# Landmark stage of a fused embedding, attention and experts kernel: a new order of work on all engines, and a shorter inverse root

**Profiler page.** One profiled execution on the slowest core, in us unless ns is written; L12 is line 12 of the kernel. 1 busy time (PEld: TensorE's weight loads), 2 busy tenths in 40 slices (PEclk: granted clock), 3 DMA queues, 4 the chain that ended last, 5 costly groups with the idle time before them and its releaser, 6 DMA issues. The chain is left out here.

```text
span 1734.2 us, 38457 instructions
## 1 busy us (share of the span) xinstructions
PE 1399.7 (81%) x13448; PEld 950.8 (55%) x13448; DVE 1072.2 (62%) x3104; ACT 763.6 (44%) x1546; POOL 552.8 (32%) x577
## 2 busy tenths in 40 slices
PE   5067888888887888799997889888898977667668
PEld 3055666656655666599994545455454543333245
DVE  4758677788888776466664767677676751001035
ACT  2135455565555554355553565656656551101000
POOL 3477766577777650022201101101010000000013
PEclk9569688899999889899998999999999987888865
DMA  5022122122221210100003000100000006888823
GB/s 104 21 66 66 49 58 62 51 66 64 64 62 53 62 49 17 36 16 9 22 22 139 26 19 16 31 16 28 19 20 27 16 6 248 360 356 335 357 88 134
DMA packets 45273, 141.37 MB, mean 82 GB/s; under 512 B 9013, under 2 KB 20890, under 8 KB 40986
## 3 DMA queue, kind: packets, MB, share of 16 engines
q1 hardware_dynamic: 29426, 108.29, 17.1%
q0 software_dynamic: 14592, 31.67, 6.7%
q10 hardware_dynamic: 1176, 0.25, 0.1%
HBM read 118.89 MB, written 21.28 MB: 81 GB/s over the span
## 5 line engine op out<-in xcount | busy, mean ns | idle before, releaser
L714 PE MATMUL psum<-lm_k,lm_ql 128*128 128x512 f32 x192 | 109.4, 653 | 43.0 <-ACT lm_p L862 43.0
L671 PE MATMUL psum<-lm_hnT,late_room 96*128 96x288 f32 (+1 forms) x384 | 135.0, 517 | 9.8 <-ACT lm_hnT L784 9.8
L1866 PE MATMUL psum<-ex_w,ex_xg 64*32 64x512 f32 (+1 forms) x768 | 85.9, 587 | 45.8 <-DMA ex_w<-in_L_ffn_w 40.6
L671 PEld LDWEIGHTS psum<-lm_hnT,late_room 96*128 96x128 f32 x384 | 93.0, 250 | 40.7 <-ACT lm_hnT L784 14.2
L1905 DVE COPY ex_hT<-psum 128x768 f32<-128x768 f32 x16 | 15.3, 958 | 159.2 <-PE psum L1876 159.2
L862 ACT ACTIVATE lm_p<-psum,lm_small 128x576 f32<-128x576 f32 x96 | 71.2, 742 | 81.5 <-DVE lm_small L969 81.4
L1644 DVE TENSOR_REDUCE at_neg<-psum 128x12 f32<-128x768 f32 (+1 forms) x80 | 76.0, 951 | 39.9 <-PE psum L1358 35.0
L1898 ACT ACTIVATE ex_hs<-psum 128x768 f32<-128x768 f32 x16 | 13.0, 812 | 182.5 <-PE psum L1866 182.5
L1357 PE MATMUL psum<-at_kl,at_qb 128*128 128x512 f32 (+1 forms) x160 | 85.6, 617 | 7.4 <-DMA at_qb<-q_rows 5.1
L1533 ACT ACTIVATE at_e<-at_e 128x768 f32<-128x768 f32 (+1 forms) x80 | 67.0, 837 | 55.8 <-DVE at_e L1645 54.7
L1137 PE MATMUL psum<-pi_r,pi_q 64*64 64x80 f32 (+1 forms) x2304 | 83.9, 226 | 4.7 <-DVE pi_r L1189 4.7
(11 more groups left out here) (291 smaller groups left out, 3576.2 us busy)
## 6 DMA issues: line engine op xcount, KB each, us to landing
ex_w<-in_L_ffn_w SPq DMA_DIRECT2D x32, 2304.0 KB, 12.6
q_rows<-lm_q SPq DMA_DIRECT2D x16, 528.0 KB, 2.7
at_qb<-q_rows SPq DMA_DIRECT2D x16, 528.0 KB, 3.5
out<-h POOLq DMA_DIRECT2D x16, 384.0 KB, 2.9
attn_rows<-lm_x SPq DMA_DIRECT2D x16, 192.0 KB
pi_x_in<-attn_rows SPq DMA_DIRECT2D x16, 192.0 KB, 2.5
router_rows<-at_CT SPq DMA_DIRECT2D x16, 132.0 KB, 2.3
co_CT<-router_rows SPq DMA_DIRECT2D x16, 132.0 KB, 2.5
```

The lines of the kernel that those rows point to most:

```text
L671: last = nc.tensor.matmul(ps[:, bank(product), 0:width], c.wT[:, e, lo:lo + P], hnT[:, e, c0:c0 + width], start=(e == 0), stop=(e == 1))
L714: nc.tensor.matmul(ps[:, bank(product), 0:512], ql[:, 2 * p:2 * p + 2, :], src[:, 0:512], start=True, stop=True)
L1866: last = nc.tensor.matmul(hid[u][R32 * j:R32 * j + R32, c0:c0 + n], x, w, start=(k == 0), stop=(k == 3))
```

**Old kernel.**

| | before |
|---|---|
| median of three runs | 1737.89 us (1735.11 to 1749.91) |
| profiled execution, its own time | 1735.84 us |
| span of the profiled execution | 1734.2 us |
| mean granted TensorE clock, share of full speed | 0.872 |
| busy share of the whole span | PE 81%, VectorE (DVE) 62%, ScalarE (ACT) 44%, GpSimd (POOL) 32% |
| 400 to 450 us, inside the landmark stage | PE 40.89, DVE 44.67, ACT 29.22, POOL 35.72 us busy of 50; granted clock 0.95 |
| 200 to 250 us, inside it too | PE 45.11, DVE 38.68, ACT 25.27, POOL 33.20 us busy of 50; granted clock 0.80 |

**Reference program.**

```python
emb = word_e + seg_e + posi_e + modal_e + delay_e + age_e + npi_e   # delay_e, age_e: sin(t*w + b)
h   = (emb - mu) * rsqrt(var + 1e-12) * gamma + beta                # text rows of h
x   = layernorm(h, eps=1e-5)
q, k, v = split(pad(x) @ w_qkv.T); q = q * d**-0.5                  # 576 rows with padding
ql, kl  = means of q and k over groups of 9 rows                    # 64 landmarks
attn2 = softmax(ql @ kl.T)                                          # later inverted by iteration
out3  = softmax(ql @ k.T) @ v                                       # softmax(sim3) @ v
```

**Patch.** The order of work inside a turn is new on TensorE, ScalarE and VectorE, and so is the list of PSUM slots. On TensorE, the q0 and v projections move from before sim2 to behind the scores of the first two pairs. The 16 image rows of the transposed probabilities share one bank for four pairs, so that ScalarE copies them out in two instructions instead of six, the first behind its fifth exponential. The output sums `u` and `uT` use slots A1 and A3. The 11-step inverse roots become a logarithm and an exponential on ScalarE and three steps on VectorE. The sum of the gathered row pairs moves from GpSimd to VectorE, and the moments of the next sample's embedding move to the start of the turn. An explicit load of one ScalarE table set follows the sine. The work on TensorE is the same in amount. Of functions that are only moved or split the text leaves some out.

```diff
 LM_PRODUCTS = [("hnT0", "A0"), ("hnT1", "A1"), ("hnT2", "A2"), ("hnT3", "A3"),
-               ("k2a", "A0"), ("k2b", "A1"), ("land", "A2"), ("q1a", "A3"), ("q1b", "A0"), ("q0a", "A1"), ("q0b", "A2"),
-               ("v01", "A0"), ("v23", "A1"), ("v4", "A2"), ("sim2", "A3")]
-for _p in range(PAIRS):
-    LM_PRODUCTS += [(f"sim3_{_p}", f"S{_p % 2}"), (f"p3T_{_p}", "A1" if _p % 2 else "A3"), (f"p3I_{_p}", "A2")]
-    if _p in LM_ATTN2:
-        LM_PRODUCTS.append((LM_ATTN2[_p], "A0"))
-LM_PRODUCTS += [("u", "A0"), ("uT", "A1")]
-LM_DVE = 63
+               ("k2a", "A0"), ("k2b", "A1"), ("land", "A2"), ("q1a", "A3"), ("q1b", "A0"), ("sim2", "A1"),
+               ("sim3_0", "S0"), ("sim3_1", "S1"), ("q0a", "A2"), ("q0b", "A3"), ("v01", "A0"), ("v23", "A2"),
+               ("sim3_2", "S0"), ("p3T_0", "A1"), ("sim3_3", "S1"), ("p3T_1", "A3"), ("xT", "A0"),
+               ("sim3_4", "S0"), ("p3T_2", "A1"), ("sim3_5", "S1"), ("p3T_3", "A3"), ("p3I_0", "A2"), ("x", "A0"),
+               ("p3T_4", "A1"), ("p3T_5", "A3"), ("p3I_4", "A2"), ("u", "A1"), ("uT", "A3")]
...
             def sum_rows(b):
-                gp.wait_ge(c.gathered, b * (16 * 4 * TT) + 16 * 4 * TT)
-                nc.gpsimd.tensor_tensor(c.got[:, :, 0:2, :], c.got[:, :, 0:2, :], c.got[:, :, 2:4, :], ALU.add).then_inc(paired, 1)
                 gp.wait_ge(paired, b + 1)
-                gp.wait_ge(embedded, ONE + b)
                 nc.gpsimd.tensor_tensor(emb[:], c.got[:, :, 0, :], c.got[:, :, 1, :], ALU.add).then_inc(halfway, 1)
...
+                def turn_probs(p):
+                    te.wait_ge(exp3, ONE + b * PAIRS + (p + 1))
+                    if p % 4 == 0:
+                        S.claim(te, f"p3I_{p}", b)
+                    S.claim(te, f"p3T_{p}", b)
+                    last = nc.tensor.transpose(ps[0:NI, bank("p3I_0"), HW * (p % 4):HW * (p % 4) + HW], p3[:, p % 3, PAD:PAD + NI],
+                                               c.ident)
+                    if p in (3, 5):
+                        last.then_inc(S.full("p3I_0"), 1)
+                    if p == 4:
+                        te.wait_ge(half_squared, b + 1)
+                    for k in range(TT):
+                        c0 = PAD + NI + P * k
+                        last = nc.tensor.transpose(ps[:, bank(f"p3T_{p}"), HW * k:HW * k + HW], p3[:, p % 3, c0:c0 + P], c.ident)
+                    last.then_inc(S.full(f"p3T_{p}"), 1)
...
                 rows("q1a", 128, 0, HALF)
                 rows("q1b", 128, HALF, HALF)
-                rows("q0a", 0, PAD, N // 2)
-                rows("q0b", 0, PAD + N // 2, N // 2)
-                for k in range(TT + 1):
-                    product = ("v01", "v23", "v4")[k // 2]
-                    rows_n, c0 = (P, PAD + NI + P * k) if k < TT else (NI, PAD)
...
                 te.wait_ge(ql_ready, b + 1)
                 S.claim(te, "sim2", b)
...
                 scores(0)
                 scores(1)
-                for p in range(PAIRS):
-                    if p + 2 < PAIRS:
-                        scores(p + 2)
-                    if p == 4:
-                        S.claim(te, "x", b)
-                    if p == 5:
-                        te.wait_ge(half_squared, b + 1)
-                    turn_probs(p)
-                    if p == 1:
-                        attn2_turned()
-                    if p >= 4:
-                        attn2_squared(p - 4)
-
+                rows("q0a", 0, PAD, N // 2)
+                rows("q0b", 0, PAD + N // 2, N // 2, signal=False)
+                values("q0b", TT, N // 2).then_inc(S.full("q0b"), 1)
+                S.claim(te, "v01", b)
+                values("v01", 0, 0)
+                values("v01", 1, H).then_inc(S.full("v01"), 1)
+                S.claim(te, "v23", b)
+                values("v23", 2, 0)
+                values("v23", 3, H).then_inc(S.full("v23"), 1)
+                scores(2)
+                turn_probs(0)
+                scores(3)
+                turn_probs(1)
+                attn2_turned()
+                scores(4)
+                turn_probs(2)
+                scores(5)
+                S.claim(te, "x", b)
+                turn_probs(3)
+                attn2_squared(0)
+                turn_probs(4)
+                attn2_squared(1)
+                turn_probs(5)
...
+            def roots(w, b):
+
+                sc.wait_ge(varied[w], b + 1)
+                nc.scalar.activation(lnv[:, w, :], mv[:, w, :, 1], ACT.Ln, bias=eps[:, w:w + 1]).then_inc(logged[w], 1)
+                sc.wait_ge(logged[w], b + 1)
+                nc.scalar.activation(rstd[:, w, :], lnv[:, w, :], ACT.Exp, scale=-0.5).then_inc(rooted[w], 1)
...
+            def tables():
+                nc.scalar.preload_act_table_set("natural_log_exp_and_others")
+
+            def turn(b, following, second):
+
+                sc.wait_ge(S.full("v23"), ONE + b * S.uses["A2"])
...
+                if following:
+                    roots(0, b + 1)
                 for part, half in (("k2a", 0), ("k2b", 1)):
                     S.wait_full(sc, part, b)
                     copy(k2[:, HALF * half:HALF * half + HALF], ps[:, bank(part), 0:HALF]).then_inc(S.free(part), 1)
+                if second:
+                    rounds(b + 2)
                 S.wait_full(sc, "land", b)
                 copy(land[:], ps[:, bank("land"), 0:4 * M].rearrange("p (k m) -> p k m", k=4), 1.0 / L
                      ).then_inc(S.free("land"), 1)
@@ -837,73 +860,80 @@
...
-                for part, half in (("q0a", 0), ("q0b", 1)):
-                    S.wait_full(sc, part, b)
-                    copy(q0[:, 0, N // 2 * half:N // 2 * half + N // 2], ps[:, bank(part), 0:N // 2]).then_inc(S.free(part), 1)
-                if first:
-                    rounds(b + 2)
                 if second:
                     sines(b + 2)
-                for k, part in enumerate(("v01", "v23", "v4")):
-                    S.wait_full(sc, part, b)
-                    if k < 2:
-                        copy(v[:, 2 * k:2 * k + 2, :], ps[:, bank(part), 0:2 * H].rearrange("p (k h) -> p k h", k=2)).then_inc(S.free(part), 1)
-                    else:
-                        copy(v[0:NI, TT, :], ps[0:NI, bank(part), 0:H]).then_inc(S.free(part), 1)
+                    tables()
                 sc.wait_ge(sub2, b + 1)
                 nc.scalar.activation(w2[:], w2[:], ACT.Exp).then_inc(exp2, 1)
-                for p in range(PAIRS + 1):
-                    if p < PAIRS:
-                        sc.wait_ge(max3, b * PAIRS + (p + 1))
-
-                        if p >= 3:
-                            S.wait_full(sc, f"p3I_{p - 3}", b)
-                        src = ps[:, bank(f"sim3_{p}"):bank(f"sim3_{p}") + 2, :].rearrange("p k n -> p (k n)")[:, 0:NP]
-                        nc.scalar.activation(p3[:, p % 3, :], src, ACT.Exp, bias=small[:, 3, p:p + 1],
-                                             accum_out=small[:, 4, p:p + 1]).then_inc(exp3, 1)
-                    if p:
-                        q = p - 1
-                        S.wait_full(sc, f"p3I_{q}", b)
-                        copy(p3T[0:NI, TT, q, :], ps[0:NI, bank(f"p3I_{q}"), 0:HW]).then_inc(S.free(f"p3I_{q}"), 1)
-                        if q == 1:
-                            S.wait_full(sc, "xT", b)
-                            copy(x2T[:], ps[:, bank("xT"), 0:3 * HW].rearrange("p (k m) -> p k m", k=3)).then_inc(S.free("xT"), 1)
-                        if q == 5:
-                            squares(b)
+
+                def exps(p):
+                    sc.wait_ge(max3, b * PAIRS + (p + 1))
+
+                    if p >= 3:
+                        S.wait_full(sc, f"p3T_{p - 3}", b)
+                    src = ps[:, bank(f"sim3_{p}"):bank(f"sim3_{p}") + 2, :].rearrange("p k n -> p (k n)")[:, 0:NP]
+                    nc.scalar.activation(p3[:, p % 3, :], src, ACT.Exp, bias=small[:, 3, p:p + 1],
+                                         accum_out=small[:, 4, p:p + 1]).then_inc(exp3, 1)
+
+                def images(q, n):
+                    S.wait_full(sc, f"p3I_{q}", b)
+                    copy(p3T[0:NI, TT, q:q + n, :], ps[0:NI, bank("p3I_0"), 0:HW * n].rearrange("p (k m) -> p k m", m=HW)
+                         ).then_inc(S.free(f"p3I_{q}"), 1)
+
+                def values(part, k):
+                    S.wait_full(sc, part, b)
+                    copy(v[:, k:k + 2, :], ps[:, bank(part), 0:2 * H].rearrange("p (k h) -> p k h", k=2)).then_inc(S.free(part), 1)
+                exps(0)
+                S.wait_full(sc, "q0a", b)
+                copy(q0[:, 0, 0:N // 2], ps[:, bank("q0a"), 0:N // 2]).then_inc(S.free("q0a"), 1)
+                exps(1)
+                S.wait_full(sc, "q0b", b)
+                copy(v[0:NI, TT, :], ps[0:NI, bank("q0b"), N // 2:N // 2 + H])
+                copy(q0[:, 0, N // 2:N], ps[:, bank("q0b"), 0:N // 2]).then_inc(S.free("q0b"), 1)
+                values("v01", 0)
+                if following:
+                    roots(1, b + 1)
```

(188 more changed lines are left out.)

140 lines of the change are left out of this document (55 added, 85 removed).

**After the run.** Run time went down by 3.2%.

The changed kernel took 1685.68 us (median of four runs, 1683.26 to 1686.52) against 1736.68 us of the kernel before in the same comparison: ratio 0.9683, 95% interval 0.9639 to 0.9727.

What follows compares the result with a forecast made beforehand. TensorE was taken to bound the landmark turn: 2.7 + 1.0 - 0.7 - 0.3 = 2.7 us a turn, counted as 2.4 for imperfect overlap, 38 us over 16 turns, so 1738 - 38 = 1700 us, range 1676 to 1728 us.

Steps and rivals of the forecast that it cites:

- That TensorE bounds the turn, and that filling its waits for exponentials gives 2.7 us a turn: Landmark stage: TensorE idles only some 6 us a turn; q0 and v behind two scores remove nearly all 2.7 us.
- VectorE's shorter sequence: Landmark turn: VectorE gets lighter by some 16 small root steps and a shorter copy; no gain entered the sum.
- the 16 steps of the forecast: VectorE's inverse roots in a turn: some 16 small root steps go.
- The pair sum: VectorE: pair sum costs about 1.7 us; the copy sitting 3.46 us behind GpSimd's sum should be short again.
- The small waits on ScalarE, 1.0 us a turn: TensorE's waits for copies of E and image rows, 1.2 us a turn; grouped copies and u's other bank save 1.0.
- The wait for the queries: Before the landmark queries: next sample's embedding and short root, no longer hidden by the filler, add 0.7 us of wait.
- The moments ahead of the landmark sum: Landmark turn: moments placed before the landmark sum cost 0.3 us a turn.
- a rival for every turn: GpSimd's gathers come late for the pair sum, blocking VectorE: turns 0.6 us longer, 1748 us; slower by over 1%: 0.06.

**Why the prediction held its number and missed its mechanism.**

The forecast was 1700 us, in a range of 1676 to 1728; 1685.7 us came. The main cause of the gain is that VectorE's gapless sequence from the sum for the landmarks to the sixth and last maximum of scores, which set the turn at full clock, became 3.7 us shorter (27.76 to 24.07 us), together with the projections of q0 and v, which TensorE now does behind the first two scores as a filler and which so no longer keep this sequence waiting; the full-clock turn went from 37.08 to 33.32 us. The rest of the turn took 9.32 us before and 9.25 us after. In three other orders of the work the turn followed the stretch in the same way: 26.34 us and a turn of 35.65 us, 27.16 and 36.40, 25.68 and 34.99.

**That TensorE bounds the turn, and that filling its waits for exponentials gives 2.7 us a turn.** This step failed for every turn at full clock. With the filler move alone, in the kernel before, the kernel took 0.9999 of the time of before: the wait for exponentials (41.4 us in fifteen turns) vanished and a wait of 46.7 us for the queries, made by VectorE, came in its place. The waits on TensorE had been the shadow of VectorE's sequence, and a filler can't shorten what it does not contain. The sign was in the profile: VectorE ran without a gap over 27.8 of 37.1 us, and the turn was 37.08 us at granted clock 0.95 and at 1.00. The step holds for the seven turns before at a clock of 0.80 to 0.84: in the five of them that took 40.7 to 41.3 us VectorE stood idle 4.6 to 5.0 us for TensorE, most of it for sim2, which came behind the projections of q0 and v, and with VectorE made lighter alone (the pair sum moved) such turns still took 40.7 to 40.9 us.

**VectorE's shorter sequence.** Its lighter load was named and left out of the sum, and it is the largest part. With the filler undone in the changed kernel, its other parts alone still gave a full-clock turn of 34.98 us, 2.1 us under the 37.08 of before; the filler on top gave 1.66 us more. The parts don't add up, since each frees what the other waits for. With the 11-step roots back on VectorE its stretch grew by 3.09 us and the turn by 3.08 us, and the kernel took 1737.9 us, 0.9987 of before. With the pair sum back on GpSimd it took 1726.4 us, 0.9925 of before. By the rows of the two timelines the copy of the landmark keys gave 3.3 us, the moments that moved ahead of the landmark sum 1.8 us and the steps of the first root 1.8 us, against 1.8 us of pair sum and 0.9 us of two sums that entered. The second root, which makes up half of the 16 steps of the forecast, gave next to nothing, since its steps had stood between wide instructions. No run moves the moments alone or groups the image rows alone.

**The pair sum.** The trade, 1.75 us on VectorE against a copy held up for 3.46 us, was read rightly: moved alone in the kernel before it cut the full-clock turn by 1.43 us, though the time stayed at 1.0016 of before, with seven turns at clock 0.83 and a first turn that ended 7.5 us later. In the new order it was worth far more, because GpSimd's 3.45 us sum there holds up a four-column step (2.38 instead of 0.15 us) ahead of the queries, for which TensorE waits 46.3 us in fifteen turns, and in one of them that was looked at its granted clock fell from 1.00 to 0.50. The Trainium skill says in "SBUF — State Buffer", section "SBUF: two separate sides", that VectorE and GpSimd share a port pair as an exclusive lock, held for the whole instruction: a VectorE instruction needs it in a two-port mode, which an fp32 copy within SBUF triggers, or when it has two inputs in SBUF while GpSimd's reads SBUF. The traces agree: the held-up ones were a two-operand step, a two-operand product and a copy, and each ended within 0.3 us of a sum of GpSimd's. A four-column step with a single tensor operand was held up too, 1.39 instead of 0.17 us, in the changed kernel itself; which mode it ran in no row shows.

**The small waits on ScalarE, 1.0 us a turn.** Of this about half came. The wait for the copy of E (10.1 us in fifteen turns) is gone, but the shared bank of image rows brought one of 16.2 us where 8.7 us had been. From the end of the sixth maximum to the copy of u, where these waits lie, a turn takes 5.44 instead of 6.00 us.

**What the new order costs.** The wait for the queries, put at 0.7 us a turn, is 0.4 us (6.0 us in fifteen turns). The moments ahead of the landmark sum, put at 0.3 us, delay it by 0.9 us: the sum starts 0.99 us after the last copy of the transposed rows (hnT), which ends at 436.65 us, where it was 0.12 us before. As other work there got shorter, the way from the copy of u to the sum grew by 0.5 us only, and the same moments took 1.84 us off the stretch behind it, so the move was a gain that the forecast had booked as a cost.

**Two terms that were missing.** First, the first turn ended 14.9 us later, since VectorE stood idle 14.4 us for the second sample's gather before it had finished the first sample; with the pair sum put behind the mean shift, the kernel took 1678.1 us and half of it, 7.9 us, came back. The forecast had this wait only as a rival for every turn. It isn't the whole: the filler alone, in the kernel before, ended the first turn 7.0 us later too. Second, the clock. Before, seven of fifteen turns have a mean granted clock of 0.80 to 0.84, a mix of 1.2 and 2.4 GHz, and they took 40.2 to 41.3 us, the first 43.7; they sum to 28.7 us above turns at 37.08 us. After, two turns at 0.78 took 39.5 and 38.8 us, 11.6 us above 33.33. That is some 17 us of the 68 us that the turns lost, beside 15 x 3.75 = 56 us at full clock; the last turns, with less to do, gain 4 us less, and small differences make up the last 1 us. With the late start and 3.5 us behind the stage it makes 49.7 us.

So the number came out near by luck, by errors that cancel: 2.4 us a turn were forecast and 4.5 us came, half of the surplus paid for the late start. Why the changed kernel has fewer turns at low clock stays open. Long waits of TensorE don't explain it: with the pair sum alone moved, none was longer than 1.4 us, and seven turns still lay at 0.83. So a quarter of what the turns lost, 17 of 68 us, has no shown cause.

**What to carry to other kernels.**

Before a wait is filled, follow its releaser back: if another engine runs there without a gap, its sequence sets the turn, and the filler moves the wait to the next place. Look for the gapless stretch, count what leaves it and what enters it by the starts of its rows, since a short step between wide instructions adds less than the same step in a chain, and check whether the turn changes with TensorE's clock. A short instruction that GpSimd's long one can hold up is dangerous ahead of a value that TensorE waits for, and what is put at the head of a pipeline's first turn needs a sum of its own.

**What the runs showed of the hardware.**

Steps on four columns that each need the one before started 0.2 us apart on VectorE in a row, and added some 0.07 us each where they stood between wide instructions. Such a step (0.15 us) took 2.38 us while GpSimd added 1,536 columns in 3.45 us. At granted clock 0.83 a turn took 40.8 us whether VectorE was busy 31.1 or 29.7 us in it, while at 1.00 the same relief cut it from 37.08 to 35.65 us: which engine sets the time changes with the clock. The logarithm and the exponential of a root took 0.30 and 0.20 us on ScalarE with no table load between them, and the turn kept its two loads of 1.28 us. The Trainium skill says in "ScalarE: Activation LUTs", section "Table sets: the hidden batching unit", that one set holds both functions; the trace agrees.
